# A transformer block on eight cores: chosen 512-column products issued as two of 256, and a warm-up of fewer, wider products

## The edit

Some wide products are issued as two products of 256 columns instead of one of 512, with the same operands. `HALVED` names them by block: `a` and `b` are the two value products, `w` to `z` the output chunks 0 to 3, the digits the chunks of keys or queries. The warm-up before the first real products goes from 10 and 3 products of 128 columns to 3 of 384 and 2 of 256. The load of the second attention's `wo` waits in addition until the eighth step's heads are done. In even blocks after the first, ScalarE copies the first unit out before the first exponential instead of behind it.

```diff
...
 SPLITS = {1: [("wo", 0, 0)], 2: [("wo", 0, 1)], 3: [("wk", 1, 0), ("ctx", 0, 0)], 4: [("wk", 1, 1), ("ctx", 0, 1)],
           5: [("wq", 1, 0)], 6: [("wq", 1, 1)], 7: [("wv", 1, 0)], 8: [("wv", 1, 1), ("wo", 1, 0)], 9: [("wo", 1, 1)],
           11: [("wp", 0, 0)], 12: [("wp", 0, 1)]}
+WO_BLOCK = 4
 PIECE = 256
 
-WARM_UP = (10, 3)
+
+HALVED = {0: "b", 2: "abwx321", 3: "abyz32", 4: "abwx321", 5: "abyz3", 6: "abwx321", 7: "abyz32", 8: "abwx3210", 9: "aby",
+          10: "abwx321", 11: "abyz32", 12: "abwx", 13: "ab", 14: "ab"}
+
+
+def pieces(block, kind):
+
+    if kind in HALVED.get(block, ""):
+        return [slice(0, GTOK // 2), slice(GTOK // 2, GTOK)]
+    return [slice(0, GTOK)]
+
+WARM_UP = ((3, 3), (2, 2))
 
 
 def f32(ap):
...
             sp.dma_start(wp_raw[:, :], wp).then_inc(wp_loaded, 16)
             sp.dma_start(b2_row[:, :], b2.partition_broadcast(P)).then_inc(b2_loaded, 16)
             sp.wait_ge(split_lo["wo"], lo_ready("wo", 0, 1))
+            sp.wait_ge(heads_full, 2 * WO_BLOCK)
             load_w("wo", wo, 1)
             for p in range(PAIRS):
                 sp.wait_ge(y_done, p + 1)
...
                 if n > 0:
                     heads_high(a - 2)
                     heads_high(b - 2)
-                at = 2 if n == 0 else 0
+                at = 2 if n == 0 else 1 - n % 2
                 for unit in units[:at]:
                     proj_copy(unit)
                 exp(a)
...
 
         @block.tensor
         def _(pe):
-            def warm_up(products):
+            def warm_up(products, width):
                 for _ in range(products):
-                    pe.matmul(sum_ps[:, 0:P], ident[:, :], ident[:, :], start=True, stop=True)
+                    pe.matmul(sum_ps[:, 0:width * P], ident[:, :], ident[:, :].unsqueeze(1).to_broadcast([P, width, P]),
+                              start=True, stop=True)
 
             def split_product(dst, l_hi, l_lo, r_hi, r_lo, start=True, stop=True):
                 pe.matmul(dst, l_hi, r_hi, start=start, stop=False)
...
                 if s % (GROUPS * GSTEPS) in (0, GPAIRS):
                     pe.wait_ge(split_lo["wv"], lo_ready("wv", a, half))
                 src_hi, src_lo = ((h_hi, h_lo), (c_hi, c_lo))[a]
-                heads = slice(half * HCOL, (half + 1) * HCOL)
-                split_product(proj_ps[n % BANKS][:, :], src_hi[rows, cols], src_lo[rows, cols], w_hi["wv", a][rows, heads],
-                              w_lo["wv", a][rows, heads]).then_inc(proj_full, 1)
-
-            def proj(unit):
+                for part in pieces(s // 2, "ab"[s % 2]):
+                    heads = slice(half * HCOL + part.start, half * HCOL + part.stop)
+                    mm = split_product(proj_ps[n % BANKS][:, part], src_hi[rows, cols], src_lo[rows, cols],
+                                       w_hi["wv", a][rows, heads], w_lo["wv", a][rows, heads])
+                mm.then_inc(proj_full, 1)
+
+            def proj(unit, block_of):
                 n = NTH[unit]
                 kind, where, cs, d = unit
                 a, g, name = where // GROUPS, where % GROUPS, "w" + kind
...
                     elif not from_ctx and half == 0:
                         pe.wait_ge(h_lo_done, H_LO_AFTER[0 if where == 0 and d == 0 else GROUP_NORM[where]])
                 src_hi, src_lo = (c_hi, c_lo) if from_ctx else (h_hi, h_lo)
-                toks = slice(g * GTOK + tok_cols(d).start, g * GTOK + tok_cols(d).stop)
-                width = toks.stop - toks.start
                 for j, c in enumerate(cs):
                     cols = slice(c * P, (c + 1) * P)
-                    mm = split_product(proj_ps[n % BANKS][:, j * width:(j + 1) * width], w_hi[name, a][rows, cols],
-                                       w_lo[name, a][rows, cols], src_hi[rows, toks], src_lo[rows, toks])
+                    for part in [tok_cols(d)] if d is not None else pieces(block_of, str(c % HCH)):
+                        toks = slice(g * GTOK + part.start, g * GTOK + part.stop)
+                        at = part.start if d is None else j * DTOK
+                        mm = split_product(proj_ps[n % BANKS][:, at:at + part.stop - part.start],
+                                           w_hi[name, a][rows, cols], w_lo[name, a][rows, cols], src_hi[rows, toks],
+                                           src_lo[rows, toks])
                 mm.then_inc(proj_full, 1)
 
             def scores(s):
...
                         wait(pe, res_done, half // 2)
                     elif half % 2 == 0:
                         pe.wait_ge(sum_copied, LAST + 1)
-                cols, toks = slice(chunk * P, (chunk + 1) * P), tok_cols(d)
-                split_product(sum_ps[:, toks], w_hi["wo", a][:, cols], w_lo["wo", a][:, cols],
-                              heads_hi[:, buf, c, toks], heads_lo[:, buf, c, toks], start=chunk == 0,
-                              stop=chunk == CHUNKS - 1).then_inc(out_full, 1)
+                cols = slice(chunk * P, (chunk + 1) * P)
+                w_h, w_l = w_hi["wo", a][:, cols], w_lo["wo", a][:, cols]
+                parts = [tok_cols(d)] if d is not None else pieces(2 * half + 2 + c // 2, "wxyz"[c])
+                for first in [tok_cols(d)] if chunk == 0 else parts:
+                    pe.matmul(sum_ps[:, first], w_h, heads_hi[:, buf, c, first], start=chunk == 0, stop=False)
+                for toks in parts:
+                    pe.matmul(sum_ps[:, toks], w_h, heads_lo[:, buf, c, toks], start=False, stop=False)
+                for last in [tok_cols(d)] if chunk == CHUNKS - 1 else parts:
+                    mm = pe.matmul(sum_ps[:, last], w_l, heads_hi[:, buf, c, last], start=False, stop=chunk == CHUNKS - 1)
+                mm.then_inc(out_full, 1)
 
             def sum_turn(m):
                 _, first, n = SUMS[m]
...
+            warm_up(*WARM_UP[0])
             ln_turn(0)
+            warm_up(*WARM_UP[1])
...
```

More of the change, by code:

```diff
@@ L926, in _ @@
             pe.wait_ge(const_made, 4)
-            warm_up(WARM_UP[0])
+            warm_up(*WARM_UP[0])
             ln_turn(0)
-            warm_up(WARM_UP[1])
+            warm_up(*WARM_UP[1])
             for unit in FIRST_UNITS[:2]:
-                proj(unit)
+                proj(unit, 0)
             ln_turn(1)
             for unit in FIRST_UNITS[2:]:
-                proj(unit)
+                proj(unit, 0)
             value(0)
@@ L944, in _ @@
                 for i, unit in enumerate(units):
-                    proj(unit)
+                    proj(unit, n)
                     for chunk in early[i:i + 1]:
```

## The program it belongs to

```python
# x (128, 64, 128), ctx (128, 64, 96); 16 heads of 64, INNER 1024, FF_HID 512
def _attn(x, ctx, Wq, Wk, Wv, Wo, bo):
    q = (x @ Wq).reshape(b, n, HEADS, DHEAD)
    k = (ctx @ Wk).reshape(b, m, HEADS, DHEAD)
    v = (ctx @ Wv).reshape(b, m, HEADS, DHEAD)
    sim = einsum('bihd,bjhd->bhij', q, k) * DHEAD ** -0.5
    out = einsum('bhij,bjhd->bihd', softmax(sim), v).reshape(b, n, INNER)
    return out @ Wo + bo
h = _ln(x, g1, be1); x = _attn(h, h,   Wq1, Wk1, Wv1, Wo1, bo1) + x
h = _ln(x, g2, be2); x = _attn(h, ctx, Wq2, Wk2, Wv2, Wo2, bo2) + x
h = _ln(x, g3, be3); y = h @ Wp + bp
x = y[..., :FF_HID] * gelu(y[..., FF_HID:]) @ W2 + b2 + x
```

## Baseline

| | before |
|---|---|
| time, median of 3 runs | 189.71 us (189.28 to 199.69) |
| the profiled execution's own time | 188.1 us |
| its span on the slowest core | 186.1 us (cores: 182.5 to 186.1) |
| PE busy | 170.4 us, 92%, x2986 |
| PEld, DVE, ACT, POOL busy | 143.3, 137.0, 115.5, 75.2 us |
| chain that ended last | PE 78%, DVE 8%, issue 7% (shares of the span) |
| granted TensorE clock, slowest core | 1.000 |

### Profiler output for the unedited kernel

The page is one execution under the profiler, slowest core; times in us unless marked ns, Lnnn a source line. Parts: engine busy times, 40 slices in busy tenths (PEclk is TensorE's granted clock), DMA queues, the critical chain, the costliest instruction groups (busy, mean ns, idle before and its releaser), DMA issues.

```text
span 186.1 us, 7034 instructions; the slowest of 8 cores (182.5 to 186.1 us)
## 1 busy us (share of the span) xinstructions
PE 170.4 (92%) x2986; PEld 143.3 (77%) x2986; DVE 137.0 (74%) x297; ACT 115.5 (62%) x216; POOL 75.2 (40%) x133
## 2 busy tenths in 40 slices
PE   6799998979998899999799999799979999999795
PEld 6687866757877677887578777679868897989694
DVE  1758896866796689597669895779778889875541
ACT  4459494926693687666566876486647767765230
POOL 2592399590635018677250085332000735041200
DMA  4986005840000000000000000000000000000101
GB/s 126 248 273 203 4 2 134 151 106 4 4 0 4 4 0 4 4 0 4 0 4 7 4 0 4 4 0 4 4 4 0 4 4 2 5 4 0 35 21 56
DMA packets 3822, 6.67 MB, mean 36 GB/s; under 512 B 560, under 2 KB 1968, under 8 KB 3792
## 3 DMA queue, kind: packets, MB, share of 16 engines
q1 hardware_dynamic: 3648, 6.23, 12.9%
q10 hardware_dynamic: 144, 0.01, 0.1%
HBM read 5.71 MB, written 0.52 MB: 34 GB/s over the span
## 4 chain that ended last, share of the span: by engine, by line
PE 78%; DVE 8%; issue 7%; ACT 2%; POOL 1%; DMA 1%; DVEq 0%; ACTq 0%; POOLq 0%
PE proj_ps L767 13%; PE proj_ps L769 11%; PE proj_ps L768 11%; PE scores_ps L837 9%; PE heads_ps L865 8%; PE heads_ps L851 6%; PE sum_ps L767 4%; PE sum_ps L769 4%; PE sum_ps L768 4%; PE heads_ps L922 3%; DMA xs<-in_x 1%; DVE stats L605 1%; POOL rstd L361 1%; DVE probs L638 1%; PE scores_ps L767 1%
## 5 line engine op out<-in xcount | busy, mean ns | idle before, releaser
L513 ACT ACTIVATE heads_hi<-heads_ps 128x512 fp32r<-128x512 f32 x32 | 17.4, 596 | 31.6 <-PE heads_ps L865 31.6
L865 PE MATMUL heads_ps<-probsT,vals 64*64 64x64 f32 x1024 | 19.7, 219 | 8.1 <-issue 7.6
L630 DVE TENSOR_REDUCE row_max<-scores_ps 128x8 f32<-128x512 f32 x32 | 20.6, 685 | 7.8 <-PE scores_ps L837 7.8
L358 POOL TENSOR_TENSOR var_eps<-mean_var,eps_sb 128x2 f32<-128x2 f32 (+1 forms) x8 | 1.6, 197 | 60.2 <-DVE mean_var L608 60.2
L481 ACT ACTIVATE vals<-proj_ps 128x512 f32<-128x512 f32 x32 | 19.2, 604 | 10.5 <-PE proj_ps L769 9.5
L666 DVE TENSOR_TENSOR heads_lo<-heads_ps,heads_hi 128x512 fp32r<-128x512 f32 x32 | 20.5, 683 | 6.6 <-ACT heads_hi L513 6.6
L865 PEld LDWEIGHTS heads_ps<-probsT,vals 64*64 64x64 f32 x1024 | 17.5, 135 | 9.3 <-issue 9.1
L644 DVE TENSOR_REDUCE row_sum<-probs 128x8 f32<-128x512 f32 x32 | 21.3, 679 | 3.0 <-ACT probs L507 2.3
L653 DVE TENSOR_TENSOR probs<-probs,row_inv 128x512 f32<-128x512 f32 x32 | 21.3, 708 | 0.0
L485 ACT ACTIVATE queries<-proj_ps 128x512 f32<-128x512 f32 x32 | 18.8, 599 | 3.4 <-PE proj_ps L769 2.9
L638 DVE TENSOR_TENSOR probs<-scores_ps,row_max 128x512 f32<-128x512 f32 x32 | 20.4, 680 | 0.0
(11 more groups left out here) (123 smaller groups left out, 414.0 us busy)
## 6 DMA issues: line engine op xcount, KB each, us to landing
wo_raw<-in_wo SPq DMA_DIRECT2D x2, 512.0 KB, 7.4
wk_raw<-in_wk SPq DMA_DIRECT2D x2, 256.0 KB, 4.6
wq_raw<-in_wq SPq DMA_DIRECT2D x2, 256.0 KB, 5.5
wv_raw<-in_wv SPq DMA_DIRECT2D x2, 256.0 KB, 6.5
wq_raw<-in_wq SPq DMA_DIRECT2D x1, 512.0 KB, 3.9
wp_raw<-in_wp SPq DMA_DIRECT2D x1, 512.0 KB, 5.6
out_y<-xs SPq DMA_DIRECT2D x8, 64.0 KB, 1.6
c_raw<-in_ctxT SPq DMA_DIRECT2D x1, 384.0 KB, 9.3
```

The costliest lines, as they stand in the source:

```text
L630: dve.tensor_reduce(top, sc, AX_X, ALU.max).then_inc(max_done, 1)
L865: mm = pe.matmul(heads_ps[r * DH:(r + 1) * DH, b, at + (2 * j + c) * SEQ:at + (2 * j + c + 1) * SEQ], vals[rows, s % 2, head * DH:(head + ...
```

## A guess before measuring

The prediction took TensorE to bound the kernel in the middle blocks; 189.7 us less 7.2 of waits plus 1 for the halves gave 183.5, or 184 with one small wait left. It predicted 183.9 us, range 181.8 to 187.3.

## On the chip

Change in run time: -4.2%.

The changed kernel takes 181.72 us (median of 4 runs, 181.25 to 181.76). The ratio to the kernel before is 0.9584, with a 95% interval of 0.9552 to 0.9617: it is 4.2% faster, some 7.9 us of 189.6.

A forecast was written before the change was run, and what follows sets the result against it.

The forecast's parts named there:

- Waits without a releaser in the heads are late fetches of the next 256 instructions: TensorE's six waits inside the heads products, 7.2 us together, were read as the next 256 instructions arriving late.
- The page ahead of each wait was small products nearly alone: Pages before the heads waits were nearly all small products, passed in about 2.5 us; twenty or more wide products suffice.
- Block numbers: Where waits and page ends lie: the warm-up was to move the boundary in block 1 out of the heads.
- The forecast places of the page ends: Boundaries were to recur near the 30th and 158th product of one block and the 94th of the next.
- The period of 192 products a block: With some 20 products added to even blocks and 10 to 18 to odd ones, a block makes one and a half pages.
- The warm-up moves the first boundary out of the heads: Dropping 16 records from the warm-up was to move the boundary in block 1 from the heads into the wide products.
- All 7.2 us lie on the chain; VectorE has room to follow: All 7.2 us of heads waits were on the chain that sets the end; VectorE was busy 137.0 of 186.1 us.
- The cost of the halves, 1 us: A pair of 256-column products costs up to 0.01 us more than one of 512; about 200 pairs, 0.6 to 2 us.
- The sum: Whole kernel: 189.7 - 7.2 + 1 = 183.5 us, or 184 if one small wait stays; 183.9 us predicted.
- The way to no gain, page ends locked into the heads of every second block: Six or seven heads waits of 1.1 us stay; with the halves' cost, 190.5 us; no chance of its own given.

The follow-up runs named there:

- the kernel with fillers: Changed kernel with halved products whole and, ahead of them, as many instructions as halving had added, each a wait on a semaphore long reached: 181.39 us, 0.966 of the kernel before.

## Afterwards

### Why the prediction was right, and where it missed

**Main cause.** TensorE's code arrives in pages of 256 instructions. In the kernel before, six pages were passed in less time than the next one took to come, or met a late fetch, and TensorE stood still for 7.2 us on the slowest core, always at the end of a page inside the heads products. The change moves the page ends so that each page holds enough wide products, and 0.7 us of waits is left. It is shown from both sides. With the old warm-up of 32 more instructions put back into the changed kernel, and nothing else, six waits returned (5.1 us) and the time was 187.6 us, 0.995 of the kernel before. With the halved products made whole all eight cores waited in the heads of the same three blocks, 2.5 us on the slowest; with as many idle instructions set in their place one such wait was left, on one core, and the time was 0.966 of the kernel before, against 0.977 without halves and 0.958 for the change itself. Below, a block is one of the kernel's 16 rounds of scores, heads and wide products.

**The cause and the terms, point by point.**

- *Waits without a releaser in the heads are late fetches of the next 256 instructions.* Right: the first instructions behind the six waits are numbers 956, 1212, 1980, 3004, 4028 and 4796 of TensorE, multiples of 256 apart, and a 16,384-byte packet of the fetch queue starts 2.4 to 2.8 us ahead of each.
- *The page ahead of each wait was small products nearly alone, and "a page that holds twenty or more wide products lasts long enough."* Missed for two of the six waits. The pages that ended in blocks 3 and 11 held 24 and 9 wide products and lasted 8.2 and 4.8 us; their packets started 7.5 and 3.5 us after the page was entered instead of 0.4 to 1.5. Nor are twenty needed when the packet is on time: in the changed kernel pages with 8 to 15 pass without a wait. In block 3 the evidence points to the data loads. With the new warm-up alone, and so the early load of `wo`, all eight cores waited 1.5 to 4.0 us there, and with the late load, ScalarE's new order and no halves 0.7 to 1.2 us; with the early load put back into the changed kernel, a packet started 6.7 us late on one core and TensorE waited 2.9 us.
- *Block numbers.* Off by one at the start: the first two waits, read as those of blocks 1 and 2, lie in blocks 2 and 3. The forecast places of the page ends (30th and 158th product of one block, 94th of the next) were some 16 to 18 products too far on; they are near the 14th, 142nd and 76th. The period of 192 products a block was right, and the pages still hold enough, but with little to spare: the shortest last 3.3 to 3.6 us, and a packet that starts as usual has its page ready 3.0 to 3.6 us after the one ahead was entered.
- *The warm-up moves the first boundary out of the heads.* Right in kind: the boundary lies behind the heads of block 2. The new warm-up alone in the kernel before removed three of the six waits (blocks 2, 5 and 13) and gave a ratio of 0.984 (0.979 to 0.989). Block 3 was worse, with a wait of 3.4 us, its packet behind the early load of `wo`.
- *All 7.2 us lie on the chain; VectorE has room to follow.* Right. The blocks that had a wait are 1.16 to 1.65 us shorter (0.41 in block 11), 7.44 us together; VectorE is busy for 137.3 us against 137.0. TensorE's waits for it are 3.9 us against 3.3, and none of them lies in these blocks, before or after.
- *The cost of the halves, 1 us.* Mis-sized. Against the changed kernel with its products whole, the ten blocks that wait in neither are 0.4 us longer together for 146 added products, 0.003 us each, so some 0.5 us for the 209 of the whole kernel. The 1 us had been taken from two starts rounded to 0.12 and 0.23 us, and twice the one less the other is mostly rounding.
- *ScalarE's earlier copy.* The sum has no term for it. With ScalarE's old order put back, four even blocks were 0.13 to 0.16 us longer each on all eight cores, because a product of TensorE had to wait for its PSUM buffer: 0.6 us.
- *The sum.* 183.9 us was given as likeliest; it is 181.72, a hair below the lower end of 181.8. The gain is 7.9 us (by the ratio) instead of 5.8. Three terms of one sign make nearly all of the 2.1 us between. The waits were entered at the 7.2 us of their rows, less 0.4 for one that may stay, but the heads groups got 7.6 us shorter: a wait costs some 0.2 us more than its row says, which counts from the end of the last record. That is 0.8 us; the halves make 0.5 and ScalarE's order 0.6.
- *The way to no gain, page ends locked into the heads of every second block.* It did not come about in the change, but it is a real neighbour: 32 instructions more at the start bring it, at 187.6 us. That the forecast places of the page ends could be 16 to 18 products off and the waits still go was in part luck: with the 32 instructions they lie another 16 products further in the same direction, and waits stand in six blocks again.

**What each part carries.** The warm-up sets the phase, the halves keep it from drifting, and the late load brings the fetch of block 3 nearer to its time. Without halves the kernel took 183.3 us (ratio 0.977); with the early load a core waited 2.9 us in block 3, and the one execution measured took 183.15 us. The late load makes the fetch of block 3 less late but not safe: with it in place that wait was still 0.2 us on one core of the changed kernel, 1.1 us on one core of the kernel with fillers, 0.7 to 1.2 us on all cores without halves, and up to 1.3 us on five cores of the run in which only ScalarE's order differed. ScalarE's new order carries 0.6 us, which the times are too coarse to show (ratio 0.953 without it, 0.958 with it, intervals that overlap).

**What stays open.** Why the packet for the page that ends in block 11 starts 3.5 us late in the kernel before, when no data moves in those 3.5 us, was not found. It is late on all eight cores (3.5 to 4.2 us), and in the changed kernel too (4.1 to 4.6 us), where it costs the 0.50 us that is left there. Why block 3's packet is later on some cores than on others was not tried either.

### What to carry to other kernels

When the busiest engine waits for nothing that the profile names, count its instructions up to each wait: if the counts are equal modulo 256, they are code pages. What starved them here was a run of some 127 small products, passed in 2.1 to 2.5 us, or a late fetch. Then the number of instructions ahead of the run, not their work, decides: choose the warm-up, or whether a wide product is issued whole or in halves, so that page ends fall among wide products, and keep large loads away from the moment when a short page asks for the next. Any later edit that adds or removes instructions on that engine moves all page ends behind it; 32 instructions made the difference here between a ratio of 0.958 and one of 0.995. And where times scatter by more than the effect, compare the length of the same block on all cores: that showed 0.15 us a block which no wait row and no time did.

### What the runs showed of the hardware beyond that

- On the slowest core of the kernel before, a fetch packet takes about 1 us on its queue (0.9 to 1.4), but after the six waits TensorE goes on only 2.4 to 2.8 us after its start.
- With data loads on the queue the fetch packet can start 5 to 7.5 us after its page is entered. Of the kernel before, the DMA queues from 33.3 us, where TensorE enters the page, to 40.7 us, and then from 40.7 to 43.3 us (packets, MB, share of 16 engines):

```profile
q1 hardware_dynamic: 487, 1.19, 93.0%
...
q1 hardware_dynamic: 16, 0.03, 3.2%
q8 instruction: 1, 0.02, 2.6%
```

- 418 instructions that only look at a semaphore long reached, set among wide products of 0.23 us, are not free: they follow each other at 0.11 us, and the stretch of twelve blocks took 1.4 us longer with them than with the 209 added products of the halves, in whose place they stood (medians of the cores, 108.0 against 106.6 us).
